# Position convolution on sixteen 32x32 tiles of TensorE, in sets of 24 channels and quarters of the images

### What is the reference?

```
pos = lax.conv_general_dilated(x.transpose(0, 2, 1), pos_conv_w, (1,), [(K // 2, K // 2)], feature_group_count=G)
pos = pos[:, :, :l_] + pos_conv_b[None, :, None]
h = x + jax.nn.gelu(pos, approximate=False).transpose(0, 2, 1)
h = _ln(h, ln0_g, ln0_b)
```

### What was edited?

The 192 channels are cut in 8 sets of 24 (two groups of 12), 4 sets to a half. Set r sits in partitions 32r to 32r+23, so that the weights are 128 partitions by 32 columns in place of 96 by 96. The images are cut in quarters. Product (r, c) of a tap multiplies set r with quarter c on the 32x32 tile of TensorE in row group r and column group c, and writes partitions 32c to 32c+31 of bank r. A half of the channels fills four banks; there are two halves one after the other, each over all tokens. The turns in and out are products with the identity on tiles in place of transposes. ScalarE copies the second half's turned x and applies Gelu in 8 pieces of 256 columns; all turns back come after all Gelus, and VectorE first adds all 8 tiles and then takes their statistics.

```diff
@@ -1362,6 +1362,10 @@
 
 TAPS = 2 * SEQ - 1
 L = 12
+SETS = 4
+SW = HD2 // SETS
+QIMG = IMG // SETS
+QTOK = TOK // SETS
 
 
 def position(nc, a, kept):
@@ -1369,27 +1373,28 @@
 
     ctx, sb, bank, sem = scope(nc)
     with ctx:
-        w = sb("pos_w", [HD2, 2, TAPS, HD2])
-        cols = sb("pos_cols", [HD2, 2])
+        w = sb("pos_w", [P, 2, TAPS, 32])
+        cols = sb("pos_cols", [P, 2, SETS])
         rows = sb("pos_rows", [P, 2, D])
-        xT = sb("pos_xT", [HD2, 2, TOK])
-        pT = sb("pos_pT", [HD2, 2, TOK])
+        xT = sb("pos_xT", [P, 2, TOK])
+        pT = sb("pos_pT", [P, 2, SETS, QTOK])
         bn = sb("pos_bn", [P, NT, 8])
         var = sb("pos_var", [P, NT])
         half = sb("pos_neg_half", [P, 1])
-        acc = [bank(f"pos_acc{i}") for i in range(4)]
-        turn = [bank(f"pos_turn{i}") for i in range(2)]
+        acc = [[bank(f"pos_acc{m}{r}") for r in range(SETS)] for m in range(2)]
+        turn = [[acc[1][2 * m + hh] for hh in range(2)] for m in range(2)]
         w_in = sem("pos_w_in")
         small_in = sem("pos_small_in")
-        turned, xT_ready, conv_done, pos_ready, back_full, back_read = (
-            sem(f"pos_{n}") for n in ("turned", "xT_ready", "conv_done", "gelu_done", "back_full", "back_read"))
+        turned, xT_dve, xT_act, conv_done, pos_ready, back_full, back_read = (
+            sem(f"pos_{n}") for n in ("turned", "xT_dve", "xT_act", "conv_done", "gelu_done", "back_full", "back_read"))
         half_set, pow_asked, pow_done, dve_steps = (sem(f"pos_{n}") for n in ("half_set", "pow_asked", "pow_done", "dve_steps"))
         block = ctx.enter_context(nc.Block())
+        USED = 32 * (SETS - 1) + SW
 
         @block.sync
         def _(sp):
             sp.dma_start(w[:, :, :, :], a["pos_w"]).then_inc(w_in, 16)
-            sp.dma_start(cols[:, :], a["pos_b"]).then_inc(small_in, 16)
+            sp.dma_start(cols[:, :, :], a["pos_b"]).then_inc(small_in, 16)
             sp.dma_start(rows[:, :, :], a["pos_rows"].partition_broadcast(P)).then_inc(small_in, 16)
 
         @block.gpsimd
@@ -1401,53 +1406,63 @@
 
         @block.scalar
         def _(act):
+            for hh in range(2):
+                act.wait_ge(turned, 3 + hh)
+                nc.scalar.copy(xT[0:USED, 1, hh * HTOK:(hh + 1) * HTOK], turn[1][hh][0:USED, :]).then_inc(xT_act, 1)
             act.wait_ge(small_in, 32)
-            for n in range(4):
-                hh, m = n // 2, n % 2
-                act.wait_ge(conv_done, n + 1)
-                nc.scalar.activation(pT[:, m, hh * HTOK:(hh + 1) * HTOK], acc[n][0:HD2, :], ACT.Gelu, bias=cols[:, m:m + 1]).then_inc(pos_ready, 1)
+            for m in range(2):
+                act.wait_ge(conv_done, m + 1)
+                for r in range(SETS):
+                    nc.scalar.activation(pT[:, m, r, :], acc[m][r][:, 0:QTOK], ACT.Gelu, bias=cols[:, m, r:r + 1]).then_inc(pos_ready, 1)
 
         @block.tensor
         def _(pe):
-            for n in range(4):
-                hh, m = n // 2, n % 2
-                if n >= 2:
-                    pe.wait_ge(xT_ready, n - 1)
-                for t in range(HT):
-                    mm = nc.tensor.transpose(turn[n % 2][0:HD2, t * P:(t + 1) * P], kept.x[:, hh * HT + t, m * HD2:(m + 1) * HD2], kept.ident[:, :])
-                mm.then_inc(turned, 1)
+            for m in range(2):
+                for hh in range(2):
+                    for t in range(HT):
+                        for r in range(SETS):
+                            width = 32 if r < SETS - 1 else SW
+                            at = m * HD2 + r * SW
+                            mm = nc.tensor.matmul(turn[m][hh][r * 32:r * 32 + width, t * P:(t + 1) * P], kept.x[:, hh * HT + t, at:at + width],
+                                                  kept.ident[:, :], start=True, stop=True)
+                    mm.then_inc(turned, 1)
             pe.wait_ge(w_in, 16)
             x = xT[:, :, :].rearrange("p m (b t) -> p m b t", t=SEQ)
-            for n in range(4):
-                hh, m = n // 2, n % 2
-                pe.wait_ge(xT_ready, n + 1)
-                out = acc[n][0:HD2, :].rearrange("p (b t) -> p b t", t=SEQ)
-
-                order = sorted(range(-(SEQ - 1), SEQ), key=abs)
+            order = sorted(range(-(SEQ - 1), SEQ), key=abs)
+            for m in range(2):
+                pe.wait_ge(xT_dve, 2)
+                if m:
+                    pe.wait_ge(xT_act, 2)
                 for off in order:
                     lo, hi = max(0, -off), min(SEQ, SEQ - off)
-                    mm = nc.tensor.matmul(out[:, :, lo:hi], w[:, m, off + SEQ - 1, :], x[:, m, hh * HIMG:(hh + 1) * HIMG, lo + off:hi + off],
-                                          start=(off == 0), stop=(off == order[-1]), skip_group_check=True)
+                    for c in range(SETS):
+                        for r in range(SETS):
+                            out = acc[m][r][32 * c:32 * (c + 1), 0:QTOK].rearrange("p (b t) -> p b t", t=SEQ)
+                            rs = slice(32 * r, 32 * r + SW)
+                            mm = nc.tensor.matmul(out[:, :, lo:hi], w[rs, m, off + SEQ - 1, :], x[rs, m, c * QIMG:(c + 1) * QIMG, lo + off:hi + off],
+                                                  start=(off == 0), stop=(off == order[-1]), skip_group_check=True)
                 mm.then_inc(conv_done, 1)
-                if n == 3:
-                    for t in range(NT):
-                        pe.wait_ge(pos_ready, 2 * (t // HT + 1))
-                        if t >= 2:
-                            pe.wait_ge(back_read, t - 1)
-                        for k in range(2):
-                            mm = nc.tensor.transpose(turn[t % 2][:, k * HD2:(k + 1) * HD2], pT[:, k, t * P:(t + 1) * P], kept.ident[0:HD2, 0:HD2])
-                        mm.then_inc(back_full, 1)
+            pe.wait_ge(pos_ready, 2 * SETS)
+            for h in range(2):
+                for m in range(2):
+                    for r in range(SETS):
+                        for c in range(SETS):
+                            rs = slice(32 * c, 32 * c + SW)
+                            at = h * D + m * HD2 + r * SW
+                            mm = nc.tensor.matmul(acc[0][c][:, at:at + SW], pT[rs, m, r, h * P:(h + 1) * P], kept.ident[rs, rs], start=True, stop=True)
+            mm.then_inc(back_full, 1)
 
         @block.vector
         def _(dve):
             step = Steps(dve, dve_steps)
-            for n in range(4):
-                hh, m = n // 2, n % 2
-                dve.wait_ge(turned, n + 1)
-                nc.vector.tensor_copy(xT[:, m, hh * HTOK:(hh + 1) * HTOK], turn[n % 2][0:HD2, :]).then_inc(xT_ready, 1)
+            for hh in range(2):
+                dve.wait_ge(turned, hh + 1)
+                nc.vector.tensor_copy(xT[0:USED, 0, hh * HTOK:(hh + 1) * HTOK], turn[0][hh][0:USED, :]).then_inc(xT_dve, 1)
+            dve.wait_ge(back_full, 1)
             for t in range(NT):
-                dve.wait_ge(back_full, t + 1)
-                nc.vector.tensor_tensor(kept.n[:, t, :], kept.x[:, t, :], turn[t % 2][:, 0:D], ALU.add).then_inc(back_read, 1)
+                at = t % 2 * D
+                nc.vector.tensor_tensor(kept.n[:, t, :], kept.x[:, t, :], acc[0][t // 2][:, at:at + D], ALU.add).then_inc(back_read, 1)
+            for t in range(NT):
                 dve.wait_ge(back_read, t + 1)
                 step(nc.vector.bn_stats(bn[:, t, 0:6], kept.n[:, t, :]))
                 step(nc.vector.bn_aggr(bn[:, t, 6:8], bn[:, t, 0:6]))
@@ -2414,12 +2429,15 @@
 
     w = e["pos_conv_w"]
     group, mid = w.shape[1], w.shape[2] // 2
-    pos = np.zeros((HD2, 2, TAPS, HD2), w.dtype)
+    pos = np.zeros((P, 2, TAPS, 32), w.dtype)
     for k in range(2):
         for at in range(0, HD2, group):
             taps = w[k * HD2 + at:k * HD2 + at + group, :, mid - SEQ + 1:mid + SEQ]
-            pos[at:at + group, k, :, at:at + group] = taps.transpose(1, 2, 0)
-    o["pos_w"], o["pos_b"], o["pos_rows"] = pos, column(e["pos_conv_b"]), np.stack([e["ln0_g"], e["ln0_b"]])[None]
+            r, i = divmod(at, SW)
+            pos[32 * r + i:32 * r + i + group, k, :, i:i + group] = taps.transpose(1, 2, 0)
+    pos_b = np.zeros((SETS, 32, 2, SETS), w.dtype)
+    pos_b[:, 0:SW] = e["pos_conv_b"].reshape(2, SETS, SW).transpose(2, 0, 1)
+    o["pos_w"], o["pos_b"], o["pos_rows"] = pos, pos_b.reshape(P, 2, SETS), np.stack([e["ln0_g"], e["ln0_b"]])[None]
     o["enc_w_qkv"] = stack(lambda l: by_rows(np.concatenate([e[n][l] for n in ("Wq", "Wk", "Wv")], 1)))
     o["enc_c_qk"] = stack(lambda l: np.concatenate([column(e["bq"][l]), column(e["bk"][l])], 1))
     o["enc_w_o"], o["enc_w_1"] = (stack(lambda l: by_rows(e[n][l])) for n in ("Wo", "W1"))
```

### What did one profiled run look like?

One profiled execution on the slowest core, in us unless ns is written; L12 is line 12 of the kernel. 1 busy time (PEld: TensorE's weight loads), 2 busy tenths in 40 slices (PEclk: granted clock), 3 DMA queues, 4 the chain that ended last, 5 costly groups with the idle time before them and its releaser, 6 DMA issues. The chain is left out here.

```text
span 2328.7 us, 35892 instructions
## 1 busy us (share of the span) xinstructions
PE 1908.6 (82%) x13980; PEld 1176.8 (51%) x13980; DVE 1461.4 (63%) x2672; ACT 886.2 (38%) x1388; POOL 614.1 (26%) x489
## 2 busy tenths in 40 slices
PE   5957777776565998694899999999999999984596
PEld 4732232323222554453666667666675666753474
DVE  3754888979965211304777877777777777765232
ACT  3015646454413111002454554545545455440010
POOL 0006575746520000001132322323223132231101
PEclk9976787889785999896999999999999999996798
DMA  6010000000006988403010110110111011001684
GB/s 191 1 35 0 0 0 0 0 0 1 0 0 242 375 341 328 148 10 84 2 35 9 42 42 2 42 42 1 42 43 33 11 42 42 2 1 42 206 253 126
DMA packets 49100, 164.01 MB, mean 70 GB/s; under 512 B 11671, under 2 KB 28363, under 8 KB 40043
## 3 DMA queue, kind: packets, MB, share of 16 engines
q1 hardware_dynamic: 48170, 160.22, 21.6%
q0 software_dynamic: 768, 1.57, 0.2%
HBM read 152.54 MB, written 8.45 MB: 69 GB/s over the span
## 5 line engine op out<-in xcount | busy, mean ns | idle before, releaser
L1792 PE MATMUL enc_g<-s_enc_h1T,s_enc_w 96*128 96x512 f32 x576 | 262.2, 605 | 16.0 <-ACT s_enc_h1T L1622 16.0
L854 DVE TENSOR_TENSOR_SCAN s_mam_state<-mam_da,s_mam_dbu 128x512 f32<-128x512 f32 x192 | 220.7, 1205 | 83.9 <-ACT mam_da L662 51.5
L1579 POOL TENSOR_TENSOR s_enc_var<-s_enc_var,s_enc_neg_half 128x2 f32<-128x2 f32 x96 | 67.2, 700 | 743.3 <-DVE s_enc_var L1916 743.3
L546 POOL TENSOR_TENSOR s_mam_dbu<-s_mam_dtu,s_mam_b 128x1536 f32<-128x1536 f32 x64 | 220.0, 3440 | 152.4 <-DVE s_mam_state L854 147.9
L767 PE MATMUL mam_y<-s_mam_hc,s_kept_ident 128*128 128x512 f32 x384 | 210.2, 691 | 0.5 <-DVE s_mam_hc L860 0.5
L1802 PE MATMUL enc_g<-s_enc_w,s_enc_gT 128*128 128x192 f32 x1152 | 199.6, 330 | 0.9 <-ACT s_enc_gT L1660 0.9
L1868 DVE TENSOR_SCALAR s_enc_kbd<-s_enc_kT,s_kept_head_rows 96x512 f32<-96x512 f32 x192 | 187.0, 1041 | 17.1 <-ACT s_enc_kT L1630 17.1
L662 ACT ACTIVATE mam_da<-s_mam_dt,s_mam_decay 128x480 f32<-128x480 f32 x192 | 124.0, 659 | 182.4 <-DVE s_mam_state L854 179.0
L1802 PEld LDWEIGHTS enc_g<-s_enc_w,s_enc_gT 128*128 128x128 f32 x1152 | 185.9, 190 | 6.0 <-issue 1.7
L1728 PE MATMUL enc_g<-s_enc_hT,s_enc_w_qkv 96*96 96x512 f32 x384 | 172.6, 603 | 19.6 <-ACT s_enc_hT L1622 13.5
L1792 PEld LDWEIGHTS enc_g<-s_enc_h1T,s_enc_w 96*128 96x128 f32 x576 | 106.8, 192 | 146.7 <-issue 146.7
(11 more groups left out here) (336 smaller groups left out, 3436.3 us busy)
## 6 DMA issues: line engine op xcount, KB each, us to landing
s_ffn_w<-ffn_w SPq DMA_DIRECT2D x64, 1152.0 KB, 16.9
s_enc_w<-enc_w SPq DMA_DIRECT2D x24, 576.0 KB, 8.9
s_moe_wi<-moe_wi SPq DMA_DIRECT2D x23, 576.0 KB, 5.3
s_moe_wo<-moe_wo SPq DMA_DIRECT2D x23, 576.0 KB, 4.3
s_tok_x<-x_grid SPq DMA_DIRECT2D x6, 1296.0 KB, 12.4
s_enc_rows<-enc_rows SPq DMA_DIRECT2D x12, 576.0 KB, 6.6
s_enc_w_qkv<-enc_w_qkv SPq DMA_DIRECT2D x12, 432.0 KB, 3.5
s_tok_w_raw<-tok_w SPq DMA_DIRECT2D x3, 960.0 KB
```

The lines of the kernel that those rows point to most:

```text
L546: nc.gpsimd.tensor_tensor(dbu[s % 2][:, :, :], dtu[n % 2][:, :, :], b_sb[s % 2][:, :].unsqueeze(1).broadcast_to([P, CI, HTOK]), ALU.mult). ...
L854: nc.vector.tensor_tensor_scan(state[s % 2][:, c, :], da_bank[q % 2][:, :], dbu[s % 2][:, c, :], 0.0, ALU.mult, ALU.add).then_inc(scanned, 1)
L1792: mm = nc.tensor.matmul(ring.bank(use)[:, :], w_1[f // 2 % 2][:, j, m * P:(m + 1) * P], h1T[:, j, :], start=(j == 0), stop=(j == 1))
```

### How fast was the old version?

| what | value |
|---|---|
| time, median of 3 runs | 2332.41 us |
| time of the profiled execution | 2330.47 us |
| span of the profiled execution | 2328.7 us |
| TensorE products, busy | 1908.6 us (82%) |
| VectorE busy | 1461.4 us (63%) |
| ScalarE busy | 886.2 us (38%) |
| position stage, from its first instruction to the first of the encoder | 980.93 to 1071.59 us |
| mean granted TensorE clock | 0.901 of full |

### Did it help?

The kernel needs nearly the same time, 0.17% less.

After the change the kernel takes 2328.46 us (median of 16 runs, 2320.84 to 2332.06), against 2331.78 us before (median of 16 runs). The ratio is 0.9983 with a 95% interval of 0.9975 to 0.9992: 3.3 us faster where 30 us were predicted. The time lies above the predicted range, and the chance of 0.89 had been given to more than 0.2%, which the median does not reach.

A forecast was written before the change was run, and what follows sets the result against it. The position stage, alone between two barriers, was taken to bound the gain through its chain of weights, convolution and tail: -5 - 31 + 6 = -30 us, so 2302 us, 8 in 10 between 2288 and 2322.

The forecast's parts named there:

- the stage lies alone on the path: Position stage: it runs alone between two barriers, so each microsecond taken from its chain leaves the kernel's total.
- 5 us gained: Stage start: weights land about 7 us after issue, turns in take some 7 us, convolution starts near 989, not 994.
- the 1016 KB of the forecast: Stage start: size of the new weights block, in place of 2232 KB, expected to land about 7 us after issue.
- I take 14 ns [a pass], 28 us: Convolution on TensorE: 1984 passes at 14 ns take 28 us with a slow clock at the start, 31 us gained.
- 66 columns for the mean pass: Convolution: mean columns per pass over sixteen tiles, given as reason to go below the encoder's 17.3 ns pitch.
- tiles in different rows and in different columns of the array work at once: Convolution: both kinds of tile overlap; sixteen at a time would take 15 us, four would gain nothing.
- 6 us lost: Stage tail: four Gelus (2 us) and 128 turning instructions (about 4 us) come before VectorE's 8 us.
- a milder miss: Convolution: instruction supply cannot keep up with 4000 straight-line instructions, holding it near 40 us; no separate chance given.

### Why the gain did not come

The main cause of the measured outcome: TensorE's instructions did not arrive fast enough. The change replaces 248 passes (a pass is one of the two matmul instructions of a float32 product) by 1984, each with a weight load, in straight-line code. They came in blocks of 256 instructions, one block every 3.8 us, which is 29.8 ns for a pass, so the convolution took 57.0 us, 2.5 us less than before, with TensorE idle for 19.4 us of it. When the same number of passes on the same tiles was executed out of a short loop (same weights each time, 128 columns), it took 35.5 us, and 31.0 us with 256 instructions in a round. With 896 instructions in a round, executed twice for each half of the channels, the first round came in bursts 3.5 to 4.0 us apart and the second without a wait, while the instruction queue brought nothing. With half the columns in straight-line code it still took 54.7 us. With half the instructions and all columns, on eight tiles, it took 30.9 us, and the kernel 2306.3 us against 2330.7 us before.

Point by point:

- That the stage lies alone on the path, so that what it gains the kernel gains: right. The stage got 2.0 us shorter in the profiled executions, the kernel 3.3 us (1.9 to 5.8). With eight tiles the stage was 22.2 us shorter (68.5 against 90.7 us) and the kernel 24.4 us.
- The start, "5 us gained" because weights and turned x would both be there 7 us after the weights' issue: right in mechanism, 7.3 us in size. The products that turn x in took 5.9 us and set the start. The weights, 992 KB in the trace and not the 1016 KB of the forecast, did not: with eight tiles they were waited for last, and had come within 5.4 us.
- The convolution, "I take 14 ns [a pass], 28 us": this is the step that failed, and it carries the whole miss: the stage came out 28 us above the forecast and the convolution 28.5 us. The passes arrived at 29.8 ns. The 14 ns were chosen below the 17.3 ns at which the encoder's 32x32 products follow each other in the trace of before. Those come in bursts of at most 96 passes, 192 instructions, which is less than a block; a rate read from them holds for as long as the supply of instructions does, and says nothing of 4000 in a row. That 14 ns lies near the 14.5 ns of the loop of 256 instructions is in part luck: there the weight loads, 12.7 ns each, set the pace, and the forecast had reasoned from columns. It gave 66 columns for the mean pass, where 262,144 columns over 1984 passes are 132; the slip did not enter the sum.
- That tiles in different rows and in different columns of the array work at once, more than four of them: right, though the rows of before could not show it, as the encoder's 32x32 products lie on four tiles (L1764). In the second half of the channels, 256 passes for the taps one to five tokens away, of 214 columns on average, took 7.4 us at a granted clock of 0.53, 29 ns each; alone, such a pass would take an estimated 390 ns (214 times the 0.91 ns of before, doubled for the clock), so some thirteen were under way. As blocks came no faster than that either, this does not show the array's limit.
- The tail, "6 us lost": 7.8 us. The four Gelus took 1.6 us where 2 were expected, VectorE's part 7.2 us in place of 8.0, but the turns back took 7.0 us where 4 were set down, at a granted clock of 0.50. Behind the loop of 64 instructions the same turns ran at a mean of 0.73 and took 5.0 us, behind the loop of 256 at 0.56 and 6.3 us. Time and clock multiply to 3.5 to 3.7 us in all three, so the clock made the difference. But it was low behind the loop of 256 too, in which TensorE hardly waited, so the waits in the convolution account for 0.7 us of the tail against that loop and 2.0 us against the short one, and not for all that the clock cost.
- The instruction supply was named, as "a milder miss" near 40 us. The mechanism was right and its price was not: it was guessed without a row and left out of the sum. At 40 us the kernel would have come out at 2314 us, inside the range. One block for 3.8 us would have given 15.5 x 3.8 = 59 us, 31 us above the 28 of the sum and so 2333 us, outside it. No row of before shows that rate, as its convolution needed only 496 instructions in 59 us.

The Trainium skill, "Runtime: NRT & Kernel Launch", section "Instruction fetch mechanics", says that an engine's instructions are refilled in 16 KiB blocks of 256, and that crossing a block boundary is mostly hidden. The first half agrees with this case: 16 KB packets, bursts of 128 passes and 128 loads. The second does not where instructions are as short as these: TensorE was idle for 1 to 2 us ahead of almost every block.

### What carries over to other kernels?

Before cutting wide products into many small tiles, count the instructions and not only the columns: here straight-line code on TensorE cost 3.8 us per 256 instructions, about 15 ns each, so a pass with its weight load had a floor of 30 ns however many tiles were free. Choose the number of tiles at which the time for columns meets that floor (eight here, 30.9 us, in place of sixteen, 57.0 us), or put the small products in a loop (the loops measured here, 31.0 to 41.3 us, repeat the same taps; a loop that walks over all taps was not measured). A rate read from a short burst is no forecast for a long one: look for bursts of equal count with "issue" ahead of them, and at the queue that brings instructions.

### What did the runs show of the hardware?

- New instructions reached TensorE one 16 KB block at a time, every 3.5 to 4.0 us (4.3 GB/s), while the DMA engines were otherwise idle. The interval hardly depended on what the block's instructions did, as long as they were done sooner: 3.8 us on average with all columns, 3.6 us with half. Why a block takes that long stays open.
- TensorE kept at least 896 instructions at hand: the second round of a loop that long had no waits. The same section of the Trainium skill gives 2048 for TensorE, which fits; no run here went near that number.
- A jump back cost 0.22 to 0.26 us without a weight load, whether the round had 64 or 256 instructions.
- TensorE's granted clock fell from 1.00 to 0.50 in a convolution in which it was idle a third of the time in waits of 1 to 2 us, and stayed at 1.00 in the convolution out of the loops of 64 and 256 instructions and with eight tiles. In the loop of 896 it was 0.50 in the burst behind a wait of 2.1 us.
- Turning back with weights of 128 columns on tiles of 32 rows took 55 ns a pass over four row groups (granted clock 0.50) and 98 ns over two (0.56).
